# Moving the rough-score row copies from the sync queue to the scalar engine, in a gated cross-attention kernel

## The chip, the core and the metric

The kernel runs on one core of one Trainium2 chip. The metric is the device time of one execution in microseconds (us). Before the change three runs took 1479.7, 1481.44 and 1485.02 us; the median is 1481.44 us. The core has five engines with a queue of instructions each: PE (TensorE, matrix products), DVE (VectorE), ACT (ScalarE), POOL (GpSimd) and SP (SyncE, which here only waits and starts transfers). They run side by side and wait for one another through semaphores. An engine takes its own instructions strictly in order. Transfers (DMAs) are started by an instruction of SP or, after the change, of ACT, and then run on 16 DMA engines.

## What is computed

The input x has 128 batches of 128 rows of 256 numbers; ctx has 128 batches of 128 rows of 192. Cut to what matters, the reference is:

```python
x = x + tanh(g_xattn) * cross_attention(layernorm(x), ctx, Wq, Wk, Wv, Wo)   # 16 heads of 16, softmax over 128 keys
x = x + tanh(g_ffn) * ffn(layernorm(x), W1, b1, W2, b2)                      # ternary weights, exact gelu, 1024 wide

# in cross_attention, for each batch and head
q, k, v = x @ Wq, context @ Wk, context @ Wv
scores = einsum('bhid,bhjd->bhij', q, k) * hd ** -0.5
attn = softmax(scores, axis=-1)
out = einsum('bhij,bhjd->bhid', attn, v) @ Wo
```

## The kernel before, in words

The kernel has two phases. The first is the attention, up to about 950 us of the profile; the second is the feed-forward network. The change touches the first phase alone.

**Tiling.** The 128 batches are taken as 64 groups of two. Group `g` has a half `g.half` and a parity `g.parity` (0 or 1), and its number `g.n` is twice the half plus the parity. Here an even group is one of parity 0. Group `g.after(1)` is called g1 in the code, `g.after(2)` g2, and so on. Within a group, each of the two batches (b = 0, 1) has four units (u = 0..3) of four heads. The engines have a function each for one group (`pe_group`, `act_group`, `dve_group`, `pool_group`, `sp_group`), which writes out the order of that engine's work by hand. No scheduler moves it. Groups are unrolled at both ends and run in a loop of pairs between.

**Pipeline of a group.** Queries and keys are projected two groups ahead. Each is held as a high and a low 16-bit part: `high_q` (L625) and `high_k` (L630) on ACT write the high parts into `qk16`, `low_q` (L855) and `low_k` (L861) on DVE the low ones. A matrix product of one head needs its 16 numbers on partitions of their own, so the parts are copied by DMA from `qk16` to `qk_rows`:

- `move_rough` (L230): the high parts for the rough scores, 128 KB, one DMA for each batch. PE uses them in `rough_head` (L385), from which DVE takes the maximum of each row (`take_max`, L904).
- `move_qk` (L241, L244): all parts for the exact scores, four DMAs for each batch, used in `scores` (L423).
- `move_max` (L250): the maxima, rounded on DVE (L912, L919), transposed on PE (`transpose_max`, L400), copied on ACT (`copy_maxT`, L651), then moved in as two more rows of the exact score. It is 16 KB.

The exact scores go through the exponential on ACT (`exponentials`, L660), are split on POOL (`low_prob`, L1065) and weigh the values on PE (`weigh`, L443 to L445). `load_x` (L253, 512 KB) brings in the rows of x of a later half; DVE starts their layer norm in an odd group (`seed_x`, L790), POOL finishes it in the next even one (`root_x`, L822 last).

**Who waits.** The first exact scores of a batch wait, on PE, for that batch's `qk_moved` and `max_moved`:

```python
            if u == 0:
                pe.wait_ge(qk_moved[g.parity][b], 16 * MOVES * (g.half + 1))
                pe.wait_ge(max_moved[b], 16 * (g.n + 1))
```

The rough scores of a batch wait for `rough_moved` in the same manner. So in group g the ACT copy `copy_maxT` of g1 and the DMA `move_max` of g1 both stand before PE's first exact scores of group g1.

Of the kernel before, what the change touches and what calls it, by code (L numbers as in the profile page):

```python
# [42 lines left out]
def bass_gated_cross_attention_ternary_ffn(  # L43
# [36 lines left out]
    with ExitStack() as top:  # L80
# [142 lines left out]
        def rows_of(g, b, rows, i):  # L223
            return qk_rows[g.parity][rows, b, :, i].rearrange("d j m s -> d j (m s)")

        def move_rough(queue, g, b, high):

            queue.wait_ge(q_high, high)
            queue.wait_ge(k_high, high)
            queue.dma_start(qk_rows[g.parity][RB:RB + HD, b].rearrange("d j i m s -> d j (i m s)"),  # L230
                         qk16[g.parity][:, b, KH:QH + 1].rearrange("p i m s -> p (i m s)")).then_inc(rough_moved[g.parity][b], 16)

        def move_qk(sp, g, b, split, free):
            if free is not None:

                sp.wait_ge(scored, free)

            sp.wait_ge(q_split, split)
            sp.wait_ge(k_split, split)
            for i, half in ((0, QH), (1, KH)):  # L240
                sp.dma_start(rows_of(g, b, slice(0, HD), i), qk16[g.parity][:, b, half].rearrange("p m s -> p (m s)")  # L241
                             ).then_inc(qk_moved[g.parity][b], 16)
            for r, i in ((HD, QL), (2 * HD, QH)):
                sp.dma_start(qk_rows[g.parity][r:r + HD, b].rearrange("d j i m s -> d j (i m s)"),  # L244
                             qk16[g.parity][:, b, i:i + 2].rearrange("p i m s -> p (i m s)")).then_inc(qk_moved[g.parity][b], 16)

        def move_max(sp, g, b, copied):

            sp.wait_ge(maxT_copied, copied)
            sp.dma_start(qk_rows[g.parity][HR:SR, b].rearrange("d j i m s -> d (j i m s)"), smaxT[b][:]).then_inc(max_moved[b], 16)  # L250

        def load_x(sp, half):
            sp.dma_start(xres[:, bass.ds(half * QB, QB), :], x_v[:, bass.ds(half * QB, QB), :]).then_inc(x_in, 16)  # L253

        def load_ctx(sp, g):
            sp.dma_start(ctx_sb[g.parity][:], ctx_v[:, bass.ds(g.batch(0), 2), :]).then_inc(
                ctx_loaded[g.parity], 16)

        def sp_group(sp, g, left):

            first = isinstance(g.half, int) and g.n == 0


            def held(value):
                return value if isinstance(value, int) else sp.snap(value)

            split1, split2 = held(g.n + 2), held(g.n + 3)
            scored_before = None if first else held(2 * UNITS * g.n)
            scored_b0 = held((g.n + 3) * (2 * UNITS) - 5 * UNITS)

            max_b1, max_b0 = held(g.batch(1) + 1), held(g.batch(0) + 3)
            x_past = held(g.half + 3) if g.parity == 0 else None
            if left >= 3:

                sp.wait_ge(ctx_transposed, split1)
                load_ctx(sp, g.after(3))
            if first:

                sp.wait_ge(rough_scored, UNITS + 1)
            move_max(sp, g, 1, max_b1)  # L280
            if left >= 1:
                move_qk(sp, g.after(1), 1, split1, scored_before)
            if left >= 2:
                move_rough(sp, g.after(2), 0, split2)
            if left >= 1:
                move_max(sp, g.after(1), 0, max_b0)
            if left >= 2:
                move_rough(sp, g.after(2), 1, split2)
                move_qk(sp, g.after(2), 0, split2, scored_b0)
            if g.parity == 0 and left >= 6:  # L290

                sp.wait_ge(ln_ready, x_past)
                load_x(sp, g.half + 3)

# [313 lines left out]
        def copy_ctxT(act, g):  # L610
            act.wait_ge(ctx_transposed, g.n + 1)
            if not (isinstance(g.half, int) and g.n < 2):

                act.wait_ge(v_made, g.n - 1)
            act.copy(ctxT16[g.parity][:].rearrange("p i k t -> p (i k t)"),
                     tr_bank[0:CK].bitcast(F16)).then_inc(ctxT_copied, 1)
# [16 lines left out]
        def high_v(act, g):  # L633
            act.wait_ge(v_made, g.n + 1)
            if not (isinstance(g.half, int) and g.n < 2):

                act.wait_ge(weighed, 2 * UNITS * (g.n - 1))
            act.wait_ge(masks_picked, g.n + 1)
            for b in range(2):
                last = act.activation(v16[g.parity][:, b, :, VH:VH + HD],  # L640
                                      pv_bank[0][:, b * D:(b + 1) * D].rearrange("p (h d) -> p h d", h=HEADS),
                                      ACT.Identity, bias=0.0, scale=masks[g.parity][:, b:b + 1])
            last.then_inc(v_high, 1)
# [10 lines left out]
        def exponentials(act, g, b, u):  # L654
            n = g.batch(b) * UNITS + u
            act.wait_ge(scored, n + 1)
            if not (isinstance(n, int) and n < UNITS):

                act.wait_ge(weighed, n - (UNITS - 1))
            act.activation(prob[u][:], st_bank[u % 2][:], ACT.Exp, bias=0.0,  # L660
                           scale=masks[g.parity][:, 2 + b:3 + b]).then_inc(exp_done, 1)
# [42 lines left out]
        def act_group(act, g, left):  # L704
            first = isinstance(g.half, int) and g.n == 0
            g1, g2, g3 = g.after(1), g.after(2), g.after(3)
            before, g4 = g.after(-1), g.after(4)
            exponentials(act, g, 0, 0)
            if not first:
                high_v(act, g)  # L710
            if left >= 2:
                copy_ctxT(act, g2)
            exponentials(act, g, 0, 1)
            copy_maxT(act, g, 1)
            if left >= 2:
                high_q(act, g2)
            exponentials(act, g, 0, 2)
            if left >= 3:
                copy_xT(act, g3)
            exponentials(act, g, 0, 3)  # L720
            if not first:
                copy_attnT(act, before)
            exponentials(act, g, 1, 0)
            if left >= 2:
                high_k(act, g2)
            exponentials(act, g, 1, 1)
            if left >= 1:
                copy_maxT(act, g1, 0)
            exponentials(act, g, 1, 2)
            if left >= 4:  # L730
                apply_x(act, g4)
            exponentials(act, g, 1, 3)
            if left == 0:
                copy_attnT(act, g)
# [739 lines left out]
```

## Time and profile before

| what | value |
|---|---|
| median of three runs | 1481.44 us |
| the profiled execution, its own time | 1481.44 us |
| its span, first to last instruction | 1479.5 us |
| PE busy | 1338.8 us (90%) |
| DVE busy | 1242.6 us (84%) |
| ACT busy | 976.8 us (66%) |
| POOL busy | 838.3 us (57%) |
| DMA queue q1 | 118.56 MB, 33.1% of 16 engines' span |
| mean granted TensorE clock | 0.984 of full speed |

A busy share is the time in which an engine worked, over the span. The chain is the work that ended last, followed back from the end through what released each step. Instructions that start DMAs are not counted as busy; in the rows they carry a q behind the engine's name (SPq). A DMA's landing is the time from the issue to the arrival of its semaphore.

### The profile page before, as it was taken

To read this page: it belongs to the slowest core of one execution; us is meant where nothing else is said; L and a number is where in the kernel's file an instruction comes from. 1 tells how busy PE (TensorE), PEld (TensorE's weight loads), DVE (VectorE), ACT (ScalarE), POOL (GpSimd) and SP (SyncE) were. 2 spreads that over 40 slices of the span, in tenths; PEclk is the share of its full clock that TensorE was granted. 3 is DMA by queue.
4 is the path that set the end of the run, shared out by engine and by line. 5 is a ranking of instruction groups with operands and counts; after the bars stand their busy time and mean duration, and the time that the engine had idled before them with its cause. 6 is when DMAs were issued, how large, how long until landed. Compare 5 with 4: busy or idle time off the path is not lost.

```text
span 1479.5 us, 52947 instructions
## 1 busy us (share of the span) xinstructions
PE 1338.8 (90%) x18085; PEld 1000.5 (68%) x18085; DVE 1242.6 (84%) x2998; ACT 976.8 (66%) x1683; POOL 838.3 (57%) x1233
## 2 busy tenths in 40 slices
PE   2789999999999999999999999699999999999998
PEld 1567777777777777777777777566666666666665
DVE  6688898898898898888888898788888888888886
ACT  2577777777777777877877877464554554554553
POOL 7478888888888878888888887411111111111110
PEclk9899999999999999999999999789999999999999
DMA  2744444444454454454454444200010010010011
GB/s 70 115 102 106 111 117 105 110 116 106 109 117 107 108 118 102 103 121 109 103 120 108 102 107 94 73 16 29 28 43 28 28 43 28 28 43 28 28 43 43
DMA packets 155729, 119.00 MB, mean 80 GB/s; under 512 B 22320, under 2 KB 155440, under 8 KB 155696
## 3 DMA queue, kind: packets, MB, share of 16 engines
q1 hardware_dynamic: 155696, 118.56, 33.1%
q8 instruction: 20, 0.33, 0.1%
q14 instruction: 13, 0.11, 0.0%
HBM read 32.53 MB, written 16.78 MB: 33 GB/s over the span
## 4 chain that ended last, share of the span: by engine, by line
PE 52%; DVE 26%; issue 14%; ACT 4%; DVEq 1%; DMA 1%; POOL 1%; SPq 0%; ACTq 0%; POOLq 0%
PE bank L1225 13%; DVE smax L904 8%; PE bank L466 6%; PE bank L1255 6%; PE bank L1254 6%; PE bank L385 6%; PE bank L366 5%; DVE smax L919 3%; DVE y L1212 2%; DVE v L895 2%; DVE smax L912 2%; DVE stats L790 2%; PE bank L443 2%; PE bank L356 2%; ACT hid L1236 2%
## 5 line engine op out<-in xcount | busy, mean ns | idle before, releaser
L1065 POOL TENSOR_TENSOR prob<-prob 128x512 f16<-128x512 f32 x512 | 534.2, 1044 | 137.2 <-ACT prob L660 131.4
L660 ACT ACTIVATE prob<-bank,masks 128x512 f32<-128x512 f32 x512 | 352.2, 688 | 160.9 <-PE bank L423 152.7
L904 DVE TENSOR_REDUCE smax<-bank 128x4 f32<-128x512 f32 x512 | 345.6, 681 | 81.3 <-PE bank L385 81.3
L1319 POOL TENSOR_TENSOR xres<-xres,b2g 128x1024 f32 (+1 forms) x32 | 75.4, 2356 | 430.6 <-ACT yln L1189 413.4
L1236 ACT ACTIVATE hid<-bank,b_sb 128x512 f32<-128x512 f32 x256 | 175.8, 687 | 211.5 <-PE bank L1225 205.1
L1241 DVE TENSOR_TENSOR hidl<-hid 128x512 f16<-128x512 f32 x256 | 225.6, 881 | 80.5 <-ACT hid L1236 79.6
L1225 PE MATMUL bank<-y,w1T 128*128 128x512 f16 x1024 | 264.6, 381 | 28.8 <-DVE y L1212 27.6
L1254 PE MATMUL bank<-w2T,hid 128*128 128x256 f16 x1024 | 237.4, 273 | 0.6 <-ACT w2T L1165 0.6
L1255 PE MATMUL bank<-w2T,hidl 128*128 128x256 f16 x1024 | 237.4, 273 | 0.0
L443 PE MATMUL bank<-v,prob 128*128 128x32 f16 x2048 | 213.3, 181 | 3.1 <-POOL prob L1065 2.3
L385 PE MATMUL bank<-qk_rows 64*128 64x128 f16 x2048 | 203.7, 221 | 5.9 <-DVE smax L904 5.1
L445 PE MATMUL bank<-v,prob 128*128 128x32 f16 x2048 | 207.0, 177 | 0.0
L444 PE MATMUL bank<-v,prob 128*128 128x32 f16 x2048 | 206.5, 176 | 0.0
L423 PE MATMUL bank<-qk_rows 64*128 64x128 f16 x2048 | 203.8, 220 | 0.3 <-issue 0.3
L443 PEld LDWEIGHTS bank<-v,prob 128*128 128x128 bf16 x2048 | 164.7, 97 | 51.6 <-POOL prob L1065 2.5
L385 PEld LDWEIGHTS bank<-qk_rows 64*128 64x128 f16 x2048 | 115.4, 95 | 85.1 <-issue 43.0
L444 PEld LDWEIGHTS bank<-v,prob 128*128 128x128 bf16 x2048 | 168.0, 98 | 0.8
L1225 PEld LDWEIGHTS bank<-y,w1T 128*128 128x128 f16 x1024 | 97.9, 98 | 103.8 <-issue 34.8
L445 PEld LDWEIGHTS bank<-v,prob 128*128 128x128 f16 x2048 | 165.6, 97 | 0.0
L1254 PEld LDWEIGHTS bank<-w2T,hid 128*128 128x128 bf16 x1024 | 100.2, 98 | 39.7 <-ACT w2T L1165 1.1
L1255 PEld LDWEIGHTS bank<-w2T,hidl 128*128 128x128 f16 x1024 | 100.2, 98 | 38.5
L423 PEld LDWEIGHTS bank<-qk_rows 64*128 64x128 f16 x2048 | 114.8, 95 | 0.8 <-issue 0.6
(116 smaller groups left out, 2575.3 us busy)
## 6 DMA issues: line engine op xcount, KB each, us to landing
qk_rows<-qk SPq DMA_DIRECT2D x384, 128.0 KB, 3.4
xres<-in_x_dram SPq DMA_DIRECT2D x32, 512.0 KB, 4.3
qk_rows<-qk SPq DMA_DIRECT2D x256, 64.0 KB, 3.0
out_dram<-ystage SPq DMA_DIRECT2D x32, 512.0 KB, 2.9
ctx_sb<-in_ctx_dram SPq DMA_DIRECT2D x64, 192.0 KB, 3.9
qk_rows<-smaxT SPq DMA_DIRECT2D x128, 16.0 KB
w_raw<-in_L_ffn_W_dram SPq DMA_DIRECT2D x2, 1024.0 KB, 6.8
prob<-in_L_xattn_Wq_dram SPq DMA_DIRECT2D x1, 256.0 KB, 4.0
```

Of the source, the lines that this page charges most:

```text
L385: return pe.matmul(sm_bank[u % 2][:, c * S:(c + 1) * S], q, k, start=True, stop=True)
L423: last = pe.matmul(st_bank[u % 2][:, c * S:(c + 1) * S], k, q, start=True, stop=True)
L443: pe.matmul(o, high, v_high, start=True, stop=False)
L444: pe.matmul(o, high, v_low, start=False, stop=False)
L445: last = pe.matmul(o, low, v_high, start=False, stop=True)
L660: act.activation(prob[u][:], st_bank[u % 2][:], ACT.Exp, bias=0.0, scale=masks[g.parity][:, 2 + b:3 + b]).then_inc(exp_done, 1)
L904: dve.tensor_reduce(smax[:, b, u * UH:(u + 1) * UH], sm_bank[u % 2][:].rearrange("p (h j) -> p h j", h=UH), AX.X, ALU.max).then_inc(max_ta ...
L1065: pool.tensor_tensor(prob[u][:].bitcast(F16)[:, 0::2], prob[u][:], prob[u][:].bitcast(BF16)[:, 1::2], ALU.subtract).then_inc(prob_split, 1)
L1225: last = pe.matmul(h_bank[f % 2][:], w1T[:, k, f * P:(f + 1) * P], y16[g.parity][:, part, k, :], start=(i == 0), stop=(i == 2 * KD - 1))
L1241: dve.tensor_tensor(hidl[f % HBUF][:], hid[f % HBUF][:], hid[f % HBUF][:].bitcast(BF16)[:, 1::2], ALU.subtract).then_inc(h_split, 1)
L1254: pe.matmul(o, high, w2T[:, f, :], start=(f == 0 and b % 2 == 0), stop=False, skip_group_check=True)
L1255: last = pe.matmul(o, hidl[f % HBUF][:, b * S:(b + 1) * S], w2T[:, f, :], start=False, stop=(f == FB - 1), skip_group_check=True)
```

## The change

Two things are moved and nothing is added to the computation.

1. The two `move_rough` of group g2 leave SP's queue. ACT issues them, directly behind the exponentials of (b = 1, u = 1) and ahead of `copy_maxT` of g1. Their waits, for `q_high` and `k_high`, are now ACT's, on its own earlier work.
2. On SP, `load_x` with its wait for `ln_ready` stood at the end of an even group. It now stands behind `move_qk` of (g1, b = 1), ahead of `move_max` of (g1, b = 0).

```diff
             if left >= 1:
                 move_qk(sp, g.after(1), 1, split1, scored_before)
-            if left >= 2:
-                move_rough(sp, g.after(2), 0, split2)
+            if g.parity == 0 and left >= 6:
+
+                sp.wait_ge(ln_ready, x_past)
+                load_x(sp, g.half + 3)
             if left >= 1:
                 move_max(sp, g.after(1), 0, max_b0)
             if left >= 2:
-                move_rough(sp, g.after(2), 1, split2)
                 move_qk(sp, g.after(2), 0, split2, scored_b0)
-            if g.parity == 0 and left >= 6:
-
-                sp.wait_ge(ln_ready, x_past)
-                load_x(sp, g.half + 3)
...
             exponentials(act, g, 1, 1)
+            if left >= 2:
+                for b in range(2):
+                    move_rough(act, g2, b, g2.n + 1)
             if left >= 1:
                 copy_maxT(act, g1, 0)
             exponentials(act, g, 1, 2)
```

On SP, in the first even group, the row order changes like this (the bracket names the semaphores that an instruction waits for):

```order
 L241 DMA qk_rows<-qk_1 16x8x256
 L244 DMA qk_rows<-qk_1 16x8x512 x2
-L230 DMA qk_rows<-qk_0 16x8x512 [waits k_high,q_high]
+L253 DMA xres<-in_x_dram 128x4x256 [waits ln_ready]
 L250 DMA qk_rows<-smaxT 2x32x128 [waits maxT_copied]
-L230 DMA qk_rows<-qk_0 16x8x512 [waits k_high,q_high]
 L241 DMA qk_rows<-qk_0 16x8x256 [waits k_split,q_split,scored]
 L241 DMA qk_rows<-qk_0 16x8x256
 L244 DMA qk_rows<-qk_0 16x8x512 x2
-L253 DMA xres<-in_x_dram 128x4x256 [waits ln_ready]
 L256 DMA ctx_sb<-in_ctx_dram 128x2x192 [waits ctx_transposed]
```

The transfer of x now stands ahead of the transfer of the maxima in SP's queue, and both rough moves are gone from it. On ACT, in the even group of the loop, this stood from `high_k` to `copy_maxT`:

```order
L630 ACTIVATE qk_0<-bank 128x2x256 [waits k_made]
L656 REGISTER_ALU
L659 REGISTER_ALU [waits scored]
L660 ACTIVATE prob<-bank,masks 128x512 [waits weighed]
L647 REGISTER_ALU
L650 REGISTER_ALU [waits max_transposed]
L651 COPY smaxT<-bank 64x128 [waits max_moved0]
```

In the changed kernel, whose lines in this part have numbers lower by 3, the same place reads:

```order
L627 ACTIVATE qk_0<-bank 128x2x256 [waits k_made]
L653 REGISTER_ALU
L656 REGISTER_ALU [waits scored]
L657 ACTIVATE prob<-bank,masks 128x512 [waits weighed]
L230 DMA qk_rows<-qk_0 16x8x512 [waits k_high,q_high] x2
L644 REGISTER_ALU
L647 REGISTER_ALU [waits max_transposed]
L648 COPY smaxT<-bank 64x128 [waits max_moved0]
```

Two DMA issues now stand between the exponentials of (1, 1) and the copy of the transposed maxima.

## Rows read from the trace of the kernel before

**Rows 1.** The page: engines, and the chain that ended last, by engine.
```profile
PE 1338.8 (90%) x18085; PEld 1000.5 (68%) x18085; DVE 1242.6 (84%) x2998; ACT 976.8 (66%) x1683; POOL 838.3 (57%) x1233
PE 52%; DVE 26%; issue 14%; ACT 4%; DVEq 1%; DMA 1%; POOL 1%; SPq 0%; ACTq 0%; POOLq 0%
```

**Rows 2.** Busy time by stretch, an odd and an even group: us, busy (instructions), clock, DMA share, GB/s.
```profile
603.42:617.61 14.19, 13.09 (x231) 10.29 (x231) 13.29 (x34) 10.76 (x19) 10.89 (x19) 1.00 0.52 127
617.61:631.29 13.68, 13.02 (x231) 10.29 (x231) 11.14 (x22) 10.88 (x19) 12.43 (x21) 1.00 0.43 93
```

**Rows 3.** Waits of the whole span: engine, tile, line, waited for: us, times, longest.
```profile
DVE stats L790 <- DMA xres<-in_x_dram: 1.8, 2, 1.1
```

**Rows 4.** The chain in order of time, 60 to 120 us: start, us, what.
```profile
69.59 5.53 DMA xres<-in_x_dram
...
98.80 5.25 DMA xres<-in_x_dram
```

**Rows 5.** Timeline of SP in the even group: start, us, instruction.
```profile
626.56 0.55 SPq L230 DMA_DIRECT2D qk_rows<-qk  x1
627.56 0.54 SPq L250 DMA_DIRECT2D qk_rows<-smaxT  x1
628.21 0.55 SPq L230 DMA_DIRECT2D qk_rows<-qk  x1
628.96 1.20 SPq L241 DMA_DIRECT2D qk_rows<-qk  x2
630.21 1.23 SPq L244 DMA_DIRECT2D qk_rows<-qk  x2
631.76 0.40 SPq L253 DMA_DIRECT2D xres<-in_x_dram  x1
```

**Rows 6.** Timeline of ACT in the same stretch, with idle time before and its releaser.
```profile
625.89 0.60 ACT L630 ACTIVATE qk<-bank 128x512 f16<-128x512 f32 x1 [0.27 <-PE bank L356]
626.38 0.68 ACT L660 ACTIVATE prob<-bank,masks 128x512 f32<-128x512 f32 x1
627.28 0.26 ACT L651 COPY smaxT<-bank 64x128 f16<-64x128 f16 x1 [0.22 <-PE bank L400]
627.64 0.69 ACT L660 ACTIVATE prob<-bank,masks 128x512 f32<-128x512 f32 x1
628.22 1.08 ACT L600 ACTIVATE xln<-xres,norm 128x256 f32 x2
629.71 0.69 ACT L660 ACTIVATE prob<-bank,masks 128x512 f32<-128x512 f32 x1 [0.40 <-PE bank L423]
```

**Rows 7.** Timeline of POOL in the same stretch.
```profile
625.57 0.20 POOL L822 TENSOR_TENSOR norm<-norm,newton 128x4 f32<-128x4 f32 x1
...
628.98 1.05 POOL L1065 TENSOR_TENSOR prob<-prob 128x512 f16<-128x512 f32 x1
630.47 1.04 POOL L1065 TENSOR_TENSOR prob<-prob 128x512 f16<-128x512 f32 x1 [0.44 <-ACT prob L660]
```

**Rows 8.** Timeline of PE: weighing of (1, 0), then the next group's first exact scores.
```profile
628.85 0.18 PE L443 MATMUL bank<-v,prob 128*128 128x32 f16 x1
...
631.29 0.23 PE L423 MATMUL bank<-qk_rows 64*128 64x128 f16 x1
```

**Rows 9.** Timeline of ACT and SP in the odd group before it.
```profile
612.43 0.68 ACT L660 ACTIVATE prob<-bank,masks 128x512 f32<-128x512 f32 x1
613.59 0.26 ACT L651 COPY smaxT<-bank 64x128 f16<-64x128 f16 x1 [0.48 <-PE bank L400]
613.88 0.54 SPq L250 DMA_DIRECT2D qk_rows<-smaxT  x1
```

**Rows 10.** One line at a time, L253, L230, L241: issues on SP in ns, min/median/max.
```profile
L253 SPq DMA_DIRECT2D xres<-in_x_dram x32: 397/402/603, 1.2 to 854.5; - x32
L230 SPq DMA_DIRECT2D qk_rows<-qk x128: 547/553/692, 37.2 to 918.9; - x128
L241 SPq DMA_DIRECT2D qk_rows<-qk x256: 547/591/1420, 38.7 to 926.7; - x128
```

**Rows 11.** The same lines L253, L230, L241 in that order: landing in us.
```profile
DMA to landing us min/median/max: 3.6/4.3/6.1
DMA to landing us min/median/max: 2.9/3.2/4.0
DMA to landing us min/median/max: 2.3/3.0/4.6
```

**Rows 12.** Who waited for the transfer of the maxima (line L250).
```profile
PE bank L385: 0.6, 2
```

**Rows 13.** Busy time by stretch while a rough move runs; last column GB/s.
```profile
628.00:628.50 0.50, 0.50 (x7) 0.45 (x5) 0.50 (x1) 0.50 (x2) 0.50 (x2) 1.00 0.65 184
629.50:630.00 0.50, 0.50 (x20) 0.42 (x15) 0.50 (x2) 0.29 (x1) 0.50 (x1) 1.00 0.86 221
```

**Rows 14.** DMA issues of the page: KB each, us to landing.
```profile
ctx_sb<-in_ctx_dram SPq DMA_DIRECT2D x64, 192.0 KB, 3.9
```

## The prediction

> **What bounds the kernel now.** I read the page's engines and chain first, then the busy time of one odd and one even group, then the waits, and last the timelines of the engines in the even group from 617.61 to 631.29 us. PE is busy for 90% of the span and carries 52% of the chain, DVE 26%, ACT only 4%, transfers 1% [rows 1]. In the steady state an odd group takes 14.19 us and an even one 13.68 us, PE being busy for 13.09 and 13.02 us of them, ACT for 10.76 and 10.88 [rows 2]. So PE's stream is nearly full: what stops PE is paid nearly in full, what merely occupies ACT or SP is paid only where PE, DVE or POOL then waits. The transfers that the change moves are hardly waited for today. DVE waited for x twice, 1.8 us in all [rows 3], and PE for the maxima twice, 0.6 us in all [rows 12]; no wait for a rough move appears among the waits of the span, nor any releaser of the kind behind L230.
>
> **What the change can give.** The load of x starts earlier. Before, it is issued at 631.76, behind four transfers of move_qk [rows 5]. Its wait ends when POOL's last root step ends, 625.57 + 0.20 = 625.77 [rows 7], so after the change it goes out near 625.9, about 5.9 us earlier. Both DVE waits for x, on the chain at 69.59 and 98.80 us [rows 4], then go: at most 1.8 us for the whole run, since nobody waited later [rows 3]. I take -1.8 us; the bounds are -1.8 and 0. What is late next at those places is DVE's own queue, as in the other 26 or so odd groups. SP is also freed of two issues of 553 ns a group [rows 10], and move_qk of (g2, 0) starts some 0.6 us earlier. Its data is first used a whole group later, so that is worth nothing. Rough move b = 0 is not earlier in a way that counts: on SP it left at 626.56 [rows 5], and on ACT it can leave only once exponential (1, 1) has been started at 626.38 and the keys' high part has ended at 625.89 + 0.60 = 626.49 [rows 6], so near 626.6. Rough move b = 1 goes from 628.21 to about 627.2.
>
> **What it costs on ACT.** Each group up to the second last gets two DMA issues on ACT, 62 times two in the loop and its ends. No row shows an issue on ACT. The nearest rows are SP's for the same line: 547 to 692 ns, median 553 [rows 10]. SP's shortest issue of all these lines, 397 ns, is the lower bound (a gain is excluded, as ACT had no such instruction) and its longest, 1420 ns, the upper [rows 10]. I take 0.6 us with the step between two of them (1.20 us for two [rows 5]). If ACT issues while its exponential still runs, the two end at 626.6 + 1.2 = 627.8; if it first lets the exponential end at 627.06, they end near 628.3. copy_maxT of g1, now at 627.28 [rows 6], comes 0.5 to 1.0 us later. Behind it on ACT's queue stand exponential (1, 2), the layer norm of x and exponential (1, 3). The cover of each:
> - exponential (1, 2) ends at 628.33, and POOL takes it only at 628.98 [rows 7]: 0.65 us of cover, so POOL starts 0 to 0.4 us late.
> - exponential (1, 3) has 0.40 us of idle time ahead of it [rows 6]; it comes 0.1 to 0.6 us late, and POOL's split of it with it. PE uses that split in the next group, behind its second exact scores, more than 2 us later: nothing.
> - PE's weighing of (1, 0) at 628.85 [rows 8] reuses the bank that copy_maxT reads. The copy would end at 628.0 to 628.6: no wait, with 0.2 us of cover at the worse end.
>
> So ACT's own delay costs nothing by itself. The one path that it lies on is the maxima.
>
> **The maxima in even groups.** This is the term that decides. Before, their transfer is issued at 627.56 [rows 5] and PE needs it at 631.29 [rows 8]: 3.73 us. No row gives its landing. The nearest are the 64 KB moves, 2.3 us at least, 3.0 in the middle, 4.6 at most [rows 11]; since PE does not wait today, it is under 3.73 here. After the change three things come together. The issue is late by the 0.5 to 1.0 us of copy_maxT: 628.1 to 628.6. The load of x, 512 KB issued near 625.9 in the same SP queue, lands at 625.9 + 4.3 = 630.2 (from 629.5 to 632.0) [rows 11]. And both rough moves, 256 KB, now run in that time; one alone moves at 184 to 221 GB/s [rows 13], so the two bring about 1.2 us of transfer, half of which I let fall on x: x lands near 630.8. What SP issues behind x lands behind it: the load of ctx, issued 0.62 us after x, lands after 3.9 us against 4.3 for x [rows 11, 14], which is 0.2 us after x. The maxima then land near 631.0 to 631.6, and PE, which wants them at 631.29, waits between 0 and 0.7 us. With the best ends (x at 629.5, an own landing of 2.3 us from 628.1) they are in by 630.4, cost 0; with the worst (x at 632.0 and 0.2 more) PE waits 0.9 us. I take 0.3 us, the middle of 0 to 0.7 rounded down since some overlap is free.
>
> In an odd group no load of x is in the way. The issue goes from 613.88 [rows 9] to 614.1 to 614.7, since ACT idles 0.48 us there today, and PE needs it at 617.61 [rows 2]: 2.9 to 3.5 us remain against a middle landing of 3.0. I take 0, bound 0.4 us.
>
> The Trainium skill, page "DMA: Bandwidth & Descriptors", section "Issuing engines are not separate DMA queues", says that DMAs started by different engines run on the same 16 DMA engines and interleave, and that a second issuing engine saves only the time of issuing. By it the rough moves from ACT slow the load of x and the maxima, as reckoned above, rather than run beside them for free; were each queue to have its own transfer capacity, x would land at 630.2 and the even-group term would fall to about 0.1 us, or 3 us in all. No row of this trace shows two queues at once.
>
> **The sum.** Of the 32 loads of x [rows 10], 29 stand in groups (three are issued before the first). 29 x 0.3 = 8.7 us. With -1.8 for the waits on x and 0 for the rest: +6.9 us. The profiled execution took 1481.44 us, 1.9 us over its span, and is also the median of the runs; 1481.4 + 6.9 = 1488.3, say 1488 us.
>
> **Rivals.**
> 1. The maxima are still in time. ACT issues during the exponential (copy late by 0.5 us), x lands by 630.2 and the maxima by 631. For it: the 0.6 us in all that PE waited for them in 128 moves [rows 12], and DMA shares of only 0.43 and 0.52 [rows 2]. Against: the two queues and x pile up in one stretch of 4 us. Then only the 1.8 us of x go, perhaps with a few tenths in a few groups: 1480 us, no change. This is the way in which the kernel is not slower.
> 2. An issue on ACT is dear. It decides from about 0.9 us apiece, when both end at 628.9 in place of 627.8: copy_maxT then ends after 628.85, PE's weighing of (1, 0) waits for it [rows 8], POOL loses its cover of 0.65 us [rows 7], and the maxima are late in both parities. At 1.2 us apiece the copy ends at 629.3, PE waits 0.4 us there and some 0.2 to 0.4 at the next group's start: 62 x 0.6 = 37 us more, 1519 us. For it: the longest SP issue of 1420 ns. Against: the medians of 553 and 591 ns [rows 10].
> 3. The earlier x and the emptier SP queue help more than the waits show: each odd group reads x in DVE, its fullest engine there with 13.29 of 14.19 us [rows 2]. If x comes just in time today, and its coming early saves 0.2 us an odd group, the run gains 29 x 0.2 + 1.8 = 7.6 us: 1474 us. Against: no wait for x is on record after the first two [rows 3].
>
> **How the numbers follow.** Forecast (PE waits 0.1 to 0.9 us in even groups, +3 to +24 us): 0.45. Rival 1: 0.27. Rival 2: 0.12. Rival 3: 0.16. The range has to hold 8 in 10: it takes in rival 1 and the forecast's bounds, with +24 us and the odd groups' 0.4 x 31 = 12 us partly on top at the upper end, and reaches into rival 3: 1475 to 1510 us. A change under 0.3% (4.4 us) cannot be told from none. The forecast gives slower in 0.38 and same in 0.07; rival 1 same in 0.25 and faster in 0.02; rival 2 slower; rival 3 faster in 0.14 and same in 0.02. Together: faster 0.16, same 0.34, slower 0.50.
>
> **What would show it.** In the changed profile: ACT issues of about 0.6 us behind exponential (1, 1) of each group; copy_maxT 0.5 to 1.0 us later against the group's start; the wait of DVE for x gone; a new wait of PE for the transfer of the maxima at the first scores of odd groups (those moved in an even group), some 0.3 us on average; even groups at about 14.0 us, odd ones at 14.2. The forecast is wrong if PE's waits for the maxima stay under 1 us in total, or if PE or POOL waits for ACT appear at the weighing of (1, 0).

## The result, and the profile after

The changed kernel is slower, by 111 us: its median is 1593.46 us (1590.68 to 1598.86, four runs) against 1482.15 us before in the same comparison; the ratio is 1.0755, with a 95% interval of 1.072 to 1.079. I had forecast 1488 us and a range up to 1510.

The page of the changed kernel, with the lines that answer to [rows 1] (engines, then the DMA queues, then the chain by engine and by line):

```profile
span 1592.3 us, 52891 instructions
PE 1368.8 (86%) x18085; PEld 1014.7 (64%) x18085; DVE 1271.2 (80%) x2998; ACT 970.9 (61%) x1683; POOL 839.4 (53%) x1233
q1 hardware_dynamic: 137840, 102.30, 29.5%
q10 hardware_dynamic: 17856, 16.26, 5.4%
PE 47%; DVE 18%; DMA 14%; issue 12%; ACT 4%; ACTq 4%; DVEq 1%; POOL 0%; POOLq 0%
DMA qk_rows<-smaxT 14%; PE bank L1225 12%; PE bank L382 6%; PE bank L1255 5%; PE bank L1254 5%; DVE smax L904 5%; PE bank L353 4%; ACTq L230 3%; DVE y L1212 2%; PE bank L463 2%; PE bank L310 2%; PE bank L440 2%; PE bank L341 2%; DVE v L895 2%; PE bank L451 2%
```

The rough moves are now a queue of their own, q10. Transfers were 1% of the chain and are 14% of it, and all of that is one transfer: the 16 KB of the maxima. The waits of the changed kernel say the same, where before they gave 0.6 us [rows 12] (the two rows are PE's products and its weight loads at one and the same stop, so they aren't added):

```profile
PE bank L382 <- DMA qk_rows<-smaxT: 70.2, 49, 4.0
PEld bank L382 <- DMA qk_rows<-smaxT: 69.0, 29, 2.7
```

One even group shows how it comes about; it starts at 597.60 us. The timeline of SP in it, which answers to [rows 5]:

```profile
606.24 0.40 SPq L253 DMA_DIRECT2D xres<-in_x_dram  x1
608.48 0.56 SPq L250 DMA_DIRECT2D qk_rows<-smaxT  x1
609.25 1.20 SPq L241 DMA_DIRECT2D qk_rows<-qk  x2
610.50 1.32 SPq L244 DMA_DIRECT2D qk_rows<-qk  x2
```

The timeline of ACT, which answers to [rows 6]:

```profile
606.62 0.68 ACT L657 ACTIVATE prob<-bank,masks 128x512 f32<-128x512 f32 x1
606.81 1.21 ACTq L230 DMA_DIRECT2D qk_rows<-qk  x2
608.19 0.26 ACT L648 COPY smaxT<-bank 64x128 f16<-64x128 f16 x1 [0.89 <-PE bank L397]
```

The timeline of PE at the start of the next group, which answers to [rows 8] (L382 is `rough_head` of the changed kernel; PE runs it head by head between the exact scores, so it meets their wait first):

```profile
613.39 0.23 PE L382 MATMUL bank<-qk_rows 64*128 64x128 f16 x1 [1.79 <-DMA qk_rows<-smaxT]
```

ACT issues the rough moves while its exponential still runs, 0.19 us behind its start, and is through by 608.02. The copy follows at 608.19 (its idle time is put down to PE, but PE's transposition had been over since 607.40; what ACT did in between is the two issues). The maxima leave at 608.48. They land 4.87 us later, as the chain in that stretch has it (start, us, what):

```profile
606.81 0.55 ACTq L230
...
607.46 0.56 ACTq L230
...
608.19 0.27 ACT smaxT L648
608.48 4.87 DMA qk_rows<-smaxT
```

The time went to three places. I took the times between the first exact scores of successive groups from both traces. Even groups have a median of 16.18 us in place of 13.68; 29 of them carry a load of x: 72 us. Odd groups have a median of 14.34 in place of 14.17: 5 us. But their mean is 15.60, and that is the third place. The busy time by stretch of an even and two odd groups (us, PE, PEld, DVE, ACT, POOL busy, clock, DMA share, GB/s):

```profile
658.06:674.16 16.10, 13.09 (x231) 10.29 (x232) 11.80 (x22) 10.71 (x19) 12.37 (x21) 0.99 0.64 124
674.16:691.78 17.62, 15.59 (x232) 11.71 (x232) 14.44 (x34) 10.79 (x19) 11.89 (x20) 0.81 0.35 74
613.40:627.75 14.35, 13.09 (x232) 10.28 (x232) 13.13 (x34) 10.67 (x19) 10.95 (x18) 1.00 0.39 77
```

Both odd groups do the same work. In the one of 17.62 us the granted clock was 0.81, which means that PE ran for some 6.7 us (twice 0.19 of 17.62 us) at 1.2 in place of 2.4 GHz; PE had just stood for 2.10 us at the group's start. But the group at 613.40 followed a stop of 1.79 us without a drop, and only 12 of the 29 odd groups have a drop. Such drops make the mean of the odd groups 1.26 us longer than their median, about 36 us over 29 groups; before, the same difference came to 4 us. The first group starts 3 us earlier (52.6 in place of 55.5 us), and the five groups behind the last load of x are 4 us longer. 72 + 5 + 36 - 4 - 3 + 4 is 110, of the 112.8 us between the spans.

### The profile page after: what moved, and what is told of

Its sections match the earlier page's. It is cut to its first block, busy times and chain, and to the rows that moved or that the text cites. A ratio compares the mean times of both kernels' runs of the same rounds, so it can differ in the third digit from the quotient of the medians.

```text
span 1592.3 us, 52891 instructions
## 1 busy us (share of the span) xinstructions
PE 1368.8 (86%) x18085; PEld 1014.7 (64%) x18085; DVE 1271.2 (80%) x2998; ACT 970.9 (61%) x1683; POOL 839.4 (53%) x1233
## 4 chain that ended last, share of the span: by engine, by line
PE 47%; DVE 18%; DMA 14%; issue 12%; ACT 4%; ACTq 4%; DVEq 1%; POOL 0%; POOLq 0%
DMA qk_rows<-smaxT 14%; PE bank L1225 12%; PE bank L382 6%; PE bank L1255 5%; PE bank L1254 5%; DVE smax L904 5%; PE bank L353 4%; ACTq L230 3%; DVE y L1212 2%; PE bank L463 2%; PE bank L310 2%; PE bank L440 2%; PE bank L341 2%; DVE v L895 2%; PE bank L451 2%
## 5 line engine op out<-in xcount | busy, mean ns | idle before, releaser
L382 PE MATMUL bank<-qk_rows 64*128 64x128 f16 x2048 | 210.0, 226 | 78.0 <-DMA qk_rows<-smaxT 70.2
L382 PEld LDWEIGHTS bank<-qk_rows 64*128 64x128 f16 x2048 | 118.8, 97 | 163.0 <-DMA qk_rows<-smaxT 69.0
L420 PE MATMUL bank<-qk_rows 64*128 64x128 f16 x2048 | 210.6, 226 | 0.3 <-issue 0.3
L341 PE MATMUL bank<-xT,wq 128*128 128x256 bf16 (+1 forms) x768 | 116.1, 293 | 6.1 <-DVE wo L871 6.1
```

The costliest lines, as they stand in the source:

```text
L382: return pe.matmul(sm_bank[u % 2][:, c * S:(c + 1) * S], q, k, start=True, stop=True)
L420: last = pe.matmul(st_bank[u % 2][:, c * S:(c + 1) * S], k, q, start=True, stop=True)
```

## The experiments

Times within a group are counted from the group's start, its first exact scores. Lengths of groups and times of landing are medians over the groups that carry a load of x, or over the odd ones beside them.

**Which part of the change does it?** e1 has only the rough moves on ACT, e2 only the early load of x, e3 both orders in a single queue, and e4 ACT's issues without their transfers.

e1, against the changed kernel:

```diff
@@ sp_group
-            if g.parity == 0 and left >= 6:
-                sp.wait_ge(ln_ready, x_past)
-                load_x(sp, g.half + 3)
             if left >= 1:
                 move_max(sp, g.after(1), 0, max_b0)
             if left >= 2:
                 move_qk(sp, g.after(2), 0, split2, scored_b0)
+            if g.parity == 0 and left >= 6:
+                sp.wait_ge(ln_ready, x_past)
+                load_x(sp, g.half + 3)
```

> The changed kernel with the load of x back at the end of the even group; the rough moves stay on ACT. Theory A, two queues: while both queues have packets on the same DMA engines every packet takes about three times as long (1 KB: 47 ns alone, about 170 ns beside the other queue in the changed kernel), and the load of x only makes the overlap long. Then the loss shrinks to the overlap of the two rough moves with the maxima: 0 to 1 us a group, 1482 to 1530 us, and fewer drops of the clock. Theory B, order: the maxima are late because they stand behind 512 KB in SP's queue. Then this kernel is at 1482 to 1490 us. Theory C, ACT: the issues on ACT hold back the copy of the maxima; then most of the 111 us stays, about 1590 us.

Measured: 1505.74 us, ratio 1.016 (1.013 to 1.0191). Both kinds of group take 14.3 us and PE waits 0.3 and 0.2 us for the maxima in them. In the chain they take 3.41 us from issue to landing. A's range holds the number, B's is too low and C's too high.

e2, against the kernel before:

```diff
             if left >= 1:
                 move_qk(sp, g.after(1), 1, split1, scored_before)
+            if g.parity == 0 and left >= 6:
+                sp.wait_ge(ln_ready, x_past)
+                load_x(sp, g.half + 3)
...
-            if g.parity == 0 and left >= 6:
-                sp.wait_ge(ln_ready, x_past)
-                load_x(sp, g.half + 3)
```

> The kernel before with the load of x moved to its new place; the rough moves stay on SP at their old places. Theory A, two queues: one queue alone, packets stay at about 47 ns for 1 KB, the maxima land shortly behind x: 1480 to 1490 us. Theory B, order: nearly the whole loss is here, about 2.5 us for each of 29 even groups, 1550 us or more. Theory C, ACT: 1480 us, no loss.

Measured: 1511.22 us, ratio 1.0191 (1.0157 to 1.0225). No theory's range holds it: A and C had said 1480 to 1490 us, B 1550 or more. Even groups take 14.7 us, odd ones 14.12. The maxima now take 4.6 to 4.8 us. The chain of waits of e1:

```profile
585.31 3.41 DMA qk_rows<-smaxT
```

The chain of waits of e2:

```profile
592.54 4.82 DMA qk_rows<-smaxT
621.47 4.61 DMA qk_rows<-smaxT
```

e3 is e2 with both rough moves of SP ahead of the maxima, in one queue:

```diff
             if left >= 2:
                 move_rough(sp, g.after(2), 0, split2)
+                move_rough(sp, g.after(2), 1, split2)
             if left >= 1:
                 move_max(sp, g.after(1), 0, max_b0)
             if left >= 2:
-                move_rough(sp, g.after(2), 1, split2)
```

> All transfers on SP in the order of the changed kernel: load of x, both rough moves, then the maxima. The same bytes stand ahead of the maxima as in the changed kernel, but in one queue. Theory A, two queues: little loss, 0 to 1 us an even group, 1480 to 1510 us. Theory B, bytes ahead of the maxima: as the changed kernel, 1550 to 1590 us. Theory C, ACT: 1480 us.

Measured: 1581.6 us, ratio 1.0675 (1.063 to 1.0719), with even groups of 15.97 us and the maxima 5.3 to 5.8 us under way. B's range holds it. Nearly the whole loss without a second queue: theory A falls. Of the 12 us that the changed kernel takes beyond e3, 6 are even groups longer by 0.21 us, in which the maxima leave 0.35 us later (10.88 in place of 10.53 us after the group's start); the rest is in the odd groups with drops of the clock. The chain of e3:

```profile
570.45 5.43 DMA qk_rows<-smaxT
600.74 5.34 DMA qk_rows<-smaxT
```

The three fit together in the landing of the maxima, which I took from the arrival of their semaphores in the traces. In even groups the maxima land 12.76 us after the group's start before, 14.29 in e1 (+1.53), 14.66 in e2 (+1.90) and 16.14 in the changed kernel (+3.38). The two parts add up (3.43), and what PE pays is the landing less the 0.92 us by which the maxima were early before: 2.46 us, against 2.50 measured. That is why the parts cost 23 and 29 us alone and 111 together. The cover was there once, and of these four kernels only the two with the long waits have drops of the clock: e1 and e2 had none between 120 and 900 us, e3 and the changed kernel have.

Each landing is an issue and a way. Medians of even groups, in us:

| | issue of the maxima | issue to landing | landing |
|---|---|---|---|
| before | 9.94 | 2.82 | 12.76 |
| e1 | 10.88 | 3.40 | 14.29 |
| e2 | 9.95 | 4.71 | 14.66 |
| changed | 10.88 | 5.24 | 16.14 |

So 0.94 of the 3.38 us is the copy on ACT coming late, 0.7 by ACT's issues and 0.25 by an effect of DVE and POOL that the last section shows. It is the larger part of what e1 loses. The other 2.4 us are the longer way, most of it through the load of x. Busy time from 120 to 900 us of e1 (the clock stands behind the five engines):

```profile
120.00:900.00 780.00, 712.65 (x12527) 560.13 (x12524) 678.93 (x1521) 582.86 (x1034) 635.55 (x1039) 1.00 0.46 107
```

The same row of the changed kernel:

```profile
120.00:900.00 780.00, 666.37 (x11310) 518.67 (x11309) 624.75 (x1372) 527.67 (x936) 573.62 (x935) 0.96 0.49 98
```

e4, against the kernel before:

```diff
             exponentials(act, g, 1, 1)
+            if left >= 2:
+                for b in range(2):
+                    if not (isinstance(g.half, int) and g.half == 0):
+                        act.wait_ge(tiny_moved[g.parity][b], 16 * g.half)
+                    act.wait_ge(k_high, g2.n + 1)
+                    act.dma_start(tiny[g.parity][b][:], ident[0:16, 0:16]).then_inc(tiny_moved[g.parity][b], 16)
```

(`tiny` are four scratch tiles of 16x16 with semaphores of their own; the program waits for them once more at its end.)

> The kernel before with two more DMA issues on ACT at the place where the change puts the rough moves, each of 1 KB from a constant into a scratch tile nobody reads. It has ACT's issue time without the transfers. Theory A: 1482 to 1490 us, ACT's copy of the maxima some 0.2 to 0.9 us later. Theory B: the same. Theory C, ACT: most of the loss, over 1550 us.

Measured: 1542.69 us, ratio 1.0426 (1.0384 to 1.0468). All three theories missed this. Its waits name a transfer that the change had moved out of harm's way (us, times, longest):

```profile
DVE stats L798 <- DMA xres<-in_x_dram: 19.7, 29, 2.4
```

The timeline of DVE at one of them, with the idle time ahead in brackets:

```profile
282.72 1.40 DVE L798 BATCH_NORM_STATS2 stats<-xres 128x6 f32 x4 [0.62 <-DMA xres<-in_x_dram]
```

ACT's issues make its copy of the maxima later, SP waits for that copy, and everything behind it on SP, the load of x last, goes with it. x is issued 1.1 us into the odd group (278.23, the group starting at 277.12) in place of 0.47 (631.76 and 631.29 in [rows 5, 8]). Before, x landed 18.45 us after the even group's start and DVE wanted it at 18.6: 0.15 us to spare. Odd groups of e4 take 14.77 us without a drop of the clock, 16.8 us with one; the 19 that have one add about 40 of the 60 us.

**Is it ACT's issues, or their place?** e5 is e1 with the rough moves behind the copy of the maxima, not ahead of it; e6 is the kernel before with x behind the maxima; e7 is the changed kernel with half of x early; e8 is e4 with x behind the maxima.

```diff
# e5, act_group, against the kernel before; sp_group as in e1
             if left >= 1:
                 copy_maxT(act, g1, 0)
+            if left >= 2:
+                for b in range(2):
+                    move_rough(act, g2, b, g2.n + 1)
             exponentials(act, g, 1, 2)
```

> As e1 (rough moves on ACT, load of x at its old place), but ACT issues the two rough moves behind the copy of the maxima, not ahead of it. Theory D, the transfers land one after another, and each 128 KB move ahead of the maxima brings them in about 1.1 us later: now no rough move is ahead of them, so PE does not wait for them (their landing goes from 14.3 us after the group's start to about 12.4). What is left is ACT's 1.2 us, which now stands ahead of exponential (1, 2): POOL has 0.65 us of cover there, so 0 to 0.5 us a group, 1482 to 1510 us. Theory C, ACT's issues themselves are the loss of e1: it stays at about 1505 us or more.

Measured: 1578.86 us, ratio 1.063 (1.0595 to 1.0666). It did not do what its order says. Its timeline of ACT (an ACTq row is an issue of a DMA):

```profile
599.12 0.26 ACT L648 COPY smaxT<-bank 64x128 f16<-64x128 f16 x1 [0.21 <-PE bank L397]
599.20 1.21 ACTq L230 DMA_DIRECT2D qk_rows<-qk  x2
600.59 0.69 ACT L657 ACTIVATE prob<-bank,masks 128x512 f32<-128x512 f32 x1 [1.21 <-issue]
```

Its timeline of SP:

```profile
599.40 0.54 SPq L250 DMA_DIRECT2D qk_rows<-smaxT  x1
```

ACT starts the first rough move while its copy still runs; SP can start the maxima only when the copy has ended. So one rough move is still ahead of the maxima, and the other one beside them, and PE still waits 0.7 us in even groups. Here ACT's issues have also lost their cover: the exponential behind them stands for 1.21 us. Odd groups take 16.3 us, with x late by up to 0.3 us. The clock is the smaller part of that: those without a drop take 16.2 us. Their maxima leave 11.68 us after the start, in place of 10.80 in e1; where these 0.9 us arise stays open. Theory D, as it stood, had the wrong number, and theory C's "1505 us or more" holds it: what ACT's issues cost at this place is not separated from the rest.

```diff
# e6, sp_group of the kernel before
             if left >= 1:
                 move_max(sp, g.after(1), 0, max_b0)
+            if g.parity == 0 and left >= 6:
+                sp.wait_ge(ln_ready, x_past)
+                load_x(sp, g.half + 3)
             if left >= 2:
                 move_rough(sp, g.after(2), 1, split2)
                 move_qk(sp, g.after(2), 0, split2, scored_b0)
-            if g.parity == 0 and left >= 6:
-                sp.wait_ge(ln_ready, x_past)
-                load_x(sp, g.half + 3)
```

> The kernel before with the load of x moved earlier, but to the place directly behind the transfer of the maxima. Theory D: the landing of the maxima stays at about 12.8 us after the group's start, PE does not wait for them, and the two waits of DVE for x (1.8 us) go: 1478 to 1481 us. Rival: the four moves of exact rows and the second rough move, now behind 512 KB, come too late somewhere, or x in the same stretch disturbs more than its order says: 1485 us or more.

Measured, with 12 runs of it: 1475.62 us (1472.35 to 1480.95) against 1484.09 of before, ratio 0.9949 (0.9931 to 0.9968). This version beats both kernels. Even groups stay at 13.68 us, odd ones go from 14.17 to 14.12, no wait for x is left, and x lands 3.6 us before DVE wants it. The time is below theory D's range, and the rival is excluded. The gain is 8.5 us between the medians, 0.51%, and more than the 3 to 5 us that the groups and waits of the two profiles account for. The granted clock, a mean over the whole execution, goes with the rest: at the same 0.980 two executions of e6 took 1480.7 and 1481.0 us and eight of before 1483.7 to 1488.3, a gap of some 5 us, but e6's mean over all its executions is 0.984 and that of before 0.981. Why e6 is granted more is not shown.

In e7 `load_x` gets the parts that it is to load, and DVE waits for two landings instead of one.

```diff
# e7, sp_group of the changed kernel
-                load_x(sp, g.half + 3)
+                load_x(sp, g.half + 3, (0,))
...
                 move_qk(sp, g.after(2), 0, split2, scored_b0)
+            if g.parity == 0 and left >= 6:
+                load_x(sp, g.half + 3, (1,))
```

> The changed kernel with the load of x in two DMAs of 256 KB: the first at the early place, the second at the old place at the end of the even group. Theory D, bytes in front: the load of x brings the maxima in 1.9 us later for 512 KB, so about 0.9 to 1.1 us later for 256 KB: even groups of about 15.2 us against 16.2, and with PE waits of 1.2 us in place of 2.2 fewer drops of the clock; 1520 to 1560 us. Rival, the mere presence of a load of x in front counts and not its size: about 1590 us.

Measured: 1526.78 us, ratio 1.0282 (1.0249 to 1.0316), even groups of 15.0 us, no drops of the clock. The size of what stands in front counts: half of x, 256 KB ahead of the maxima, costs even groups 0.7 us over e1 (14.3), all of it 1.8 us.

e8 is e4 with the load of x at the place of e6:

```diff
# e8, sp_group of e4
             if left >= 1:
                 move_max(sp, g.after(1), 0, max_b0)
+            if g.parity == 0 and left >= 6:
+                sp.wait_ge(ln_ready, x_past)
+                load_x(sp, g.half + 3)
...
                 move_qk(sp, g.after(2), 0, split2, scored_b0)
-            if g.parity == 0 and left >= 6:
-                sp.wait_ge(ln_ready, x_past)
-                load_x(sp, g.half + 3)
```

> As e4 (the kernel before with two DMAs of 1 KB issued on ACT), with the load of x directly behind the transfer of the maxima. If the 60 us of e4 come from x arriving 0.6 us too late in odd groups, because ACT's issues push back everything on SP behind the copy of the maxima, and from the clock drops that follow, then they go: 1482 to 1495 us, no wait of DVE for x, few drops of the clock. If they come from ACT's issues in another way, it stays over 1530 us.

Measured: 1478.84 us, ratio 0.9966 (0.9945 to 0.9988). That is below the range that I had given. The whole 60 us of e4 are gone: they came with x arriving late, and the clock after it. Two issues a group on ACT cost about the 3 us by which e8 stands above e6, 1 to 6 us with the spread of the runs. This is their price while the maxima have cover: they leave 0.64 us later than in e6 (10.59 in place of 9.95 us), and PE does not wait for them. Where the cover is used up, as in e1 and the changed kernel, the later issue is paid.

**Does the change work once x is out of the way? And how sharp is the edge of x?** e9 is the changed kernel with the load of x directly behind the maxima; e11 has ACT's rough moves, besides, behind exponential (1, 2); e10 is the kernel before once more.

```diff
# e9, sp_group of the changed kernel (e11 the same)
-            if g.parity == 0 and left >= 6:
-                sp.wait_ge(ln_ready, x_past)
-                load_x(sp, g.half + 3)
             if left >= 1:
                 move_max(sp, g.after(1), 0, max_b0)
+            if g.parity == 0 and left >= 6:
+                sp.wait_ge(ln_ready, x_past)
+                load_x(sp, g.half + 3)
# e11, act_group, in addition
             exponentials(act, g, 1, 1)
-            if left >= 2:
-                for b in range(2):
-                    move_rough(act, g2, b, g2.n + 1)
             if left >= 1:
                 copy_maxT(act, g1, 0)
             exponentials(act, g, 1, 2)
+            if left >= 2:
+                for b in range(2):
+                    move_rough(act, g2, b, g2.n + 1)
```

> The changed kernel with only the load of x put behind the transfer of the maxima; the rough moves stay on ACT ahead of the copy of the maxima. Theory D, transfers that are issued ahead of the maxima push back their landing one after another: both groups as in e1, 14.3 us, PE waits 0.3 and 0.2 us for the maxima, hardly a drop of the clock: 1498 to 1508 us. Rival, two queues at work disturb x or the maxima beyond their order: over 1520 us.

> The kernel before, unchanged, for a second profile of it beside the others: does x arrive in time in every odd group? Its load lands only 0.1 to 0.2 us before DVE wants it in the first profile. If the 8 us by which e6 is faster than before come from this edge, this profile, or the spread of its times, shows more waits of DVE for x or more drops of the clock than e6 has; 1476 to 1490 us, ratio 1.

> As e9, with the rough moves on ACT one place later still, behind exponential (1, 2), so that the maxima are issued first in time. Theory D: the maxima land about 12.3 us after the group's start in both groups and PE does not wait for them. The rough moves leave at about 10.8, beside the load of x, and land at 14 to 16 us, where PE wants the first at 15.5 us: 0 to 0.5 us of wait for them in even groups; 1476 to 1500 us. Rival: ACT's issues cost 0.25 us a group or more wherever they stand; 1490 us or more.

Measured: e9 1503.27 us, ratio 1.0151 (1.0104 to 1.0198), as D has it: groups of 14.2 and 14.3 us, PE waiting 14.1 us in all for the maxima. e10 1481.31 us, ratio 0.9997 (0.997 to 1.0023); its profile shows two waits for x, 2.7 us together, near the start, and after them none, and no drop of the clock from 120 to 900 us. So the edge of x explains two waits and not all of the 8 us of e6; the rest stays open. e11 1491.69 us, ratio 1.0055 (1.0033 to 1.0078). D's range and the rival's both hold that number. The maxima of (g1, 0) land 12.40 us after the start of even groups, as D has it, and these take 13.68 us, as before. But odd groups take 14.46 us, and in them PE waits 0.4 us at the exact scores of (1, 0), for the other maxima. These were issued 3.70 us into the odd group, while the last exact moves of the group before and the load of ctx were still under way, and take 3.46 us to land in place of 2.2 before:

```profile
PE bank L382 <- DMA qk_rows<-smaxT: 13.7, 30, 1.6
```

The rough moves have no place on ACT, of the three tried (behind (1, 1), behind the copy, behind (1, 2)), in which it is faster than leaving them on SP.

**Only what is ahead, or all that is under way?** e12 is the changed kernel with one wait more: SP issues the exact moves behind the maxima only when these have landed.

```diff
             if left >= 1:
                 move_max(sp, g.after(1), 0, max_b0)
+                sp.wait_ge(max_moved[0], 16 * (g.n + 2))
             if left >= 2:
                 move_qk(sp, g.after(2), 0, split2, scored_b0)
```

> The changed kernel, but SP waits for the maxima of (g1, 0) to land before it issues the four moves of exact rows behind them. It asks whether transfers issued behind the maxima slow them too. Theory D in its strict form, only what is issued ahead counts: even groups stay at 16.1 to 16.2 us, about 1590 us. Rival E, all transfers in flight share the engines: without the four moves in flight the maxima land earlier, even groups of 15.0 to 15.8 us and 1530 to 1575 us.

Measured: 1512.41 us, ratio 1.0214 (1.0172 to 1.0256). Even groups take 14.72 us, with the maxima 4.0 to 4.2 us under way in the chain, and the clock no longer drops:

```profile
589.13 4.17 DMA qk_rows<-smaxT
618.06 4.00 DMA qk_rows<-smaxT
```

Adding a wait to the changed kernel takes 81 us off it. This decides between the two: transfers issued 0.77 us behind the maxima had been slowing them as well, as rival E says, though E's own ranges had the effect too small. The landing in even groups goes from 16.14 to 14.67 us. Of these 1.5 us, 1.24 are a shorter way (5.24 to 4.00 us); the other 0.24 us are an earlier issue (10.88 to 10.64), since the effect of DVE and POOL in the last section is gone too. The packets of the maxima themselves are through only 0.25 us sooner. In the changed kernel the last of them is over 1.78 us before the semaphore arrives, in e12 0.79 us (medians): most of what the transfers behind cost lies between the last packet and the semaphore. What PE still waits for is x and the rough moves ahead.

## Why the prediction was wrong, step by step

- ACT's issues: I took 0.6 us each. Measured 556 ns in the middle, 554 at least, 842 at most, for 124 of them. Right.
- The copy of the maxima 0.5 to 1.0 us later: it starts 0.79 us behind the end of PE's transposition (607.40 to 608.19), where it was 0.11 (627.17 to 627.28 before), +0.7 us. The transposition is 0.25 us later itself, by an effect that I had not seen (last section), so against the group's start it is +0.9. Right.
- ACT's delay costs nothing by itself, and the one path that it lies on is the maxima: right as it was put. While the maxima have cover it costs about 3 us in all (e8 against e6). But in the changed kernel it is 0.7 of the 3.38 us by which the maxima land later.
- x issued 5.9 us earlier and landing 4.3 us after: it goes out 8.64 us after the group's start in place of 14.15, 5.5 us earlier, and lands after 4.5 us. Nearly right. Its two early waits went, right, -1.8 us.
- **"What SP issues behind x lands behind it ... 0.2 us after x."** This step failed, and it decided. Behind x (606.24 + 4.5 = 610.7) the maxima landed at 613.35, 2.6 us later. I had read the 0.2 us from ctx behind x, one load from HBM behind another. Even for ctx it was too small: the 3.9 us [rows 14] are a median over odd and even groups, and behind x, in odd ones, ctx took 4.20 us and landed 0.5 us after x. Behind x came two rough moves and the maxima, and beside them the four exact moves, copies within SBUF. Of the latter I had written that their earlier issue "is worth nothing"; e12 shows that they cost 1.2 us of the maxima's way.
- **"one alone moves at 184 to 221 GB/s"** [rows 13], which I used for the mix. Measured in the changed kernel behind the last packet of x, which lands at 610.66, while the rough moves, the maxima and the exact moves are under way (last columns clock, DMA share, GB/s):

```profile
609.50:610.00 0.50, 0.50 (x17) 0.40 (x16) 0.50 (x2) 0.50 (x3) 0.50 (x1) 1.00 1.21 156
610.00:610.50 0.50, 0.50 (x16) 0.46 (x12) 0.50 (x2) 0.50 (x2) 0.27 (x1) 1.00 1.00 94
610.50:611.00 0.50, 0.50 (x8) 0.44 (x6) 0.50 (x2) 0.13 (x1) 0.29 (x1) 1.00 1.08 101
611.00:611.50 0.50, 0.50 (x6) 0.29 (x3) 0.31 (x1) 0.00 (x0) 0.50 (x1) 1.00 1.14 110
```

  The engines' share is full, and they move a little over half of what I had reckoned with. The 1 KB packets of the rough moves take 140 to 180 ns there in place of 46. The trace of before had a warning: x beside the exact moves, at a share of 0.96, brought 126 GB/s.

```profile
633.00:634.00 1.00, 1.00 (x25) 0.73 (x23) 1.00 (x3) 1.00 (x2) 1.00 (x2) 1.00 0.96 126
```

- The even-group term: 0.3 us forecast, 0.9 at worst; measured 2.2 us of wait and 2.5 us of group. That is the mis-sized term of the sum, by a factor of seven to eight.
- The clock was in no term. About 32 to 36 of the 111 us come from it. With waits of 0.3 us in even groups, as forecast, e1 has no drop from 120 to 900 us.
- Odd groups at 0 to 0.4 us: +0.17 us. Right.
- The weighed rule, from the Trainium skill, page "DMA: Bandwidth & Descriptors", section "Issuing engines are not separate DMA queues": DMAs of all issuing engines interleave on the same 16 DMA engines. The runs agree: one queue or two makes 1581.6 or 1593.5 us for the same order of transfers (e3 and the change). I had applied it to what was issued ahead and not to what was issued behind.
- The rivals: none came near. Rival 2 (dear issues) was the nearest with 1519 us, by a price of 1.2 us an issue that the measured 0.556 us excludes.
- Two slips in the sums decided nothing: the lower bound of +3 us leaves out the -1.8 us that the upper one has, and at 0.9 us apiece the issues end at 628.9 only if they start behind the exponential, where the comparison should be 628.3.

## What to carry to other kernels

A small transfer on which the busiest engine waits should be judged by all bytes in flight beside it, ahead and behind, on any queue; read the rate from a stretch of the trace in which the same mixture runs, not from one transfer alone. Before a big load is moved earlier, look for the small transfer that it will pass, and put it directly behind that one: in this kernel the same load gains about 8 us there and costs 29 us ahead of it. Costs of two parts of a change add up in the landing of the transfer, whether they make it leave later or travel longer, but the cover is taken off only once, so each part alone looks cheap.

## What the runs showed of the hardware

- A load of x that arrives 0.6 us late in odd groups costs 60 us over the run (e4), most of it through the clock: odd groups take 14.77 us without a drop and 16.8 with one. Here short stops that come back each pair of groups are dearer than their length. It is not so everywhere: PE's waits of 0.9 to 1.0 us for the maxima in each even group of e2, e7 and e12 brought no drop from 120 to 900 us. What tells the two apart is not shown.
- A small operation on DVE that starts while POOL's split runs lasts until the split ends. All 95 roundings (L919, 16 columns) of the changed kernel that did so, and all 69 of the kernel before, took 0.93 to 1.05 us and ended 0.03 us behind POOL's; the other 33 and 59 took 0.17 to 0.22 us. Before, in the even group, DVE's rounding of the maxima ran just ahead of POOL's split; after the change it meets it. The timeline of DVE and POOL, kernel before:

```profile
618.98 0.17 DVE L919 SCALAR_TENSOR_TENSOR smax<-smax 128x16 f16<-128x16 f32 x1
619.04 1.04 POOL L1065 TENSOR_TENSOR prob<-prob 128x512 f16<-128x512 f32 x1
```

The same timeline of the changed kernel:

```profile
598.96 1.01 DVE L919 SCALAR_TENSOR_TENSOR smax<-smax 128x16 f16<-128x16 f32 x1
598.90 1.04 POOL L1065 TENSOR_TENSOR prob<-prob 128x512 f16<-128x512 f32 x1 [0.65 <-ACT prob L657]
```

  0.17 us become 1.01, and what follows in that group is 0.25 us later: the next rounding starts 8.39 us after the group's start in place of 8.14, the maxima leave later with it. It is so in e1, e3, e4, e5, e7 and e9 too, and not in e2, e6, e8, e11 or e12. No run was made for it alone.
- ACT starts a DMA 0.2 us behind the start of its own running exponential, and 0.08 us behind that of its copy (e5), since it waits for neither. In these runs program order on ACT did not put a DMA behind the end of the work ahead of it.
